# Feed-forward jobs in a three-bank score ring: four jobs a group or three, and where the ring's count starts

## The chip, the cores and the metric

One NeuronCore of a Trainium2 chip runs the whole program. The metric is the device time of one execution in microseconds (us). TensorE is PE in the profile (its weight loads are PEld), VectorE is DVE, ScalarE is ACT, GpSimd is POOL, SyncE is SP. All matrix products leave TensorE into PSUM, which has eight banks of 128 partitions by 512 f32.

## The reference, cut to what matters

```python
xn = layernorm(x)                                   # x: 4 x 1024 x 128
attn: qkv = xn @ W_qkv.T + b_qkv                    # 16 heads of 8
      att = softmax(q @ k.T / sqrt(8)); y = (att @ v) @ W_out.T + b_out
ffn:  q4(.) = blockwise FP4 quantise and dequantise, blocks of 16
      h = silu(q4(xn) @ q4(w_gate).T) * (q4(xn) @ q4(w_up).T)   # 352 wide
      f = q4(h) @ q4(w_down).T
out = x + attn + f
```

The change touches only the last line of the feed-forward part, f, for whose product each 128-token tile of q4(h) is first transposed on TensorE.

## The kernel before, in words

**Stages.** After some 105 us of projections, quantisation and gate/up products, the kernel goes through 16 groups: 4 batches by 4 sets of 4 heads (`GROUPS`, `HG`). A group has 16 steps (`STEPS`): 2 halves of 512 queries by 8 blocks of 128 keys. A step computes four score tiles (L1130, one a head, 128 keys by 512 queries, bf16 parts), four exponentials on ACT from PSUM into `probs` (L960), and the product of the step before with the values, into `obank` (L1171, `weigh`, in two parts of eight f32 passes).

**Row maxima.** The same step also computes scores the other way round (L1094, `row_scores`, into the two double banks `mxbank`) for a later half: PE steps of group G serve the maxima of the second half of G (steps 0 to 3) and of group G+1 (steps 4 to 15). Two L1094 matmuls make one unit of 1024 columns; VectorE reduces it in one instruction (L762). A unit may start when the reduction two units back is done. A step has two units, which I call parts 0 and 1, each being: row matmul, score, row matmul, score, then one part of `weigh`. In step 0 and later the order on PE is that of `group` (L1240 to L1263). Step 1 has no `weigh` in part 0 and both in part 1.

**VectorE's other work in a group** (`group`, L776): the block maxima of h for group G+2 (L718, in step 2), a turn of the maxima (L770, in steps 4 and 12), a reciprocal of h's scales (L724, in step 10) and of the softmax denominators (L774, in step 12).

**The ring.** Score tiles and the feed-forward jobs share three PSUM banks, `bank`. Each takes an entry (`entry`, L72), numbered within the group: 16 x 4 + 4 jobs = 68 (`ENTRIES`). Entry e uses bank e % 3 (`ring`, L211), so the count starts again at each group. ACT empties entries in order and counts them in `probs_ready`. `ring_wait` (L1110) lets PE write entry e when entry e - 3 has been read; as 68 is no multiple of 3, entries 0 and 1 of a group instead wait for entries 66 and 67 of the group before, two entries back. From step 5 of the last group the ring has four banks.

**Feed-forward jobs** (`ffn_job`, L1135 on PE, L963 on ACT). A group does two token tiles, in four jobs at the ends of steps 3, 6, 11 and 14: transpose tile 0 (L1145, three matmuls), product of tile 0 (L1148, three f32 matmuls, six passes in the profile), then the same for tile 1. ACT empties the jobs: a transposed tile to `hqT` (L969, 384 columns), a product to `ffn` (L971, 128 columns). GpSimd adds `ffn` to the residual in the next group (L524), `hq` is double-buffered by groups.

**End of group.** ACT also copies `obank` out after step 0's exponentials (L980, `evacuate`).

Of the kernel before, what the change touches and what calls it, by code (L numbers as in the profile page):

```python
# [9 lines left out]
ACT = mybir.ActivationFunctionType  # L10
# [3 lines left out]
P = 128  # L14
# [12 lines left out]
FT = [(0, 128), (128, 128), (256, 96)]  # L27
# [21 lines left out]
LATE = STEPS - LEAD + 1  # L49
# [9 lines left out]
WSTEPS, XSTEPS = 9, 9  # L59


JOB_STEPS = (3, 6, 11, 14)
ENTRIES = STEPS * HG + len(JOB_STEPS)


def wait(eng, sem, value):

    if not (isinstance(value, int) and value <= 0):
        eng.wait_ge(sem, value)


def entry(s, j):  # L72

    return s * HG + j + sum(t < s for t in JOB_STEPS)


def build(nc, x, wqkv, bqk_in, bv_in, wout, bout, wgate, wup, wdown, out):
# [10 lines left out]
    with ExitStack() as ctx:  # L88
        def sb(name, shape, dt):
            return ctx.enter_context(nc.sbuf_tensor(name, shape, dt))  # L90

        def sem(name):
            return ctx.enter_context(nc.semaphore(name))


        bank = [ctx.enter_context(nc.psum_tensor(f"bank{i}", [P, 512], F32)) for i in range(3)]
# [5 lines left out]
        ident = sb("ident", [P, P], F32)  # L102
# [36 lines left out]
        w_nat = carve("probs", 1, WN)[:, 0, :]  # L139
        w_a, w_b = (carve("probs", 1, WN)[:, 0, :] for i in range(2))  # L140
        wguT = sb("wguT", [P, 2, 3 * P], F32)
        hqT = wguT[:, 0, :]
        wdT = sb("wdT", [P, 3, P], F32)
        amax_w = sb("amax_w", [P, 4, WN // BLOCK], F32)
        amax = sb("amax", [P, 4, CW // BLOCK], F32)
# [11 lines left out]
        hq = sb("hq", [P, CT, FF], F32)  # L157
        ffn = sb("ffn", [P, CT, P], F32)
# [44 lines left out]
        score_psum, probs_ready, pv_done, o_evac, vg_ready = sem("score_psum"), sem("probs_ready"), sem("pv_done"), sem("o_evac"), sem("vg_ready")  # L203
# [7 lines left out]
        def ring(G, e):  # L211

            at = e - entry(LATE, 0)
            if G < GROUPS - 1 or at < 0:
                return bank[e % 3]
            if at % 4 == 3:
                return mxbank[1][:, 512:1024]
            return bank[(entry(LATE, 0) + at % 4) % 3]

        def dens(half, n):  # L220

# [197 lines left out]
        def _(pool):  # L419
# [98 lines left out]
            def add_ffn(G):  # L518


                pool.wait_ge(probs_ready, G * ENTRIES + entry(JOB_STEPS[-1], HG) + 1)
                pool.wait_ge(bias_added, G + 1)
# [332 lines left out]
        def _(act):  # L855
# [97 lines left out]
            def exps(G, s):  # L953

                for j in range(HG):
                    e = entry(s, j)
                    act.wait_ge(score_psum, G * ENTRIES + (e + 1))
                    if j == 0:
                        wait(act, pv_done, G * STEPS + s - PSLOTS + 1)
                    nc.scalar.activation(probs[:, slot(G, s), order(G, s)[j], :], ring(G, e)[:, :], ACT.Exp,  # L960
                                         scale=SCALE).then_inc(probs_ready, 1)

            def ffn_job(G, par, s):  # L963


                e, n = entry(s, HG), JOB_STEPS.index(s)
                act.wait_ge(score_psum, G * ENTRIES + (e + 1))
                if n % 2 == 0:
                    nc.scalar.activation(hqT, ring(G, e)[:, 0:3 * P], ACT.Copy).then_inc(probs_ready, 1)  # L969
                else:  # L970
                    nc.scalar.activation(ffn[:, 2 * par + n // 2, :], ring(G, e)[:, 0:P],  # L971
                                         ACT.Copy).then_inc(probs_ready, 1)

            def evacuate(G):


                last = G == GROUPS - 1
                act.wait_ge(pv_done, G * STEPS + (BT if last else STEPS))
                wait(act, o_out, (G if last else G - 1) * 32)
                nc.scalar.activation(o_e[:, 0 if last else G % 2, :], obank[:, :], ACT.Copy).then_inc(o_evac, 1)  # L980

            def group(G, par, first, last):
                for s in range(STEPS):
                    exps(G, s)
                    if s == 0 and not first:
                        evacuate(G - 1)
                    if last and s == BT + 1:
                        evacuate(G)
                    if s in JOB_STEPS:
                        ffn_job(G, par, s)  # L990
                if last:

                    act.wait_ge(pv_done, GROUPS * STEPS)
                    for n in range(2):
                        cols = slice(n * 256, (n + 1) * 256)
                        nc.scalar.activation(o_e[:, 1, cols], obank[:, cols], ACT.Copy).then_inc(tail_evac, 1)
# [8 lines left out]
        def _(pe):  # L1005
# [104 lines left out]
            def ring_wait(G, e):  # L1110

                at = e - entry(LATE, 0)
                if G == GROUPS - 1 and at == 3:
                    pe.wait_ge(max_read, GROUPS * 32)
                elif G == GROUPS - 1 and at > 3:
                    pe.wait_ge(probs_ready, G * ENTRIES + e - 3)
                else:  # L1120
                    wait(pe, probs_ready, G * ENTRIES + (e - (1, 1, 4)[e] if e < 3 else e - 2))

            def scores(G, par, s, js):

                half, st = s // BT, s % BT
                for j in js:
                    e = entry(s, j)
                    ring_wait(G, e)
                    p, i = order(G, s)[j] % 2, order(G, s)[j] // 2
                    nc.tensor.matmul(ring(G, e)[:, :],  # L1130
                                     kst[64 * p:64 * p + SROWS, par, st // CT, i, st % CT * P:(st % CT + 1) * P],
                                     qst[64 * p:64 * p + SROWS, par, half, i, :],
                                     start=True, stop=True).then_inc(score_psum, 1)

            def ffn_job(G, par, s, tiles):  # L1135


                e, n = entry(s, HG), JOB_STEPS.index(s)
                dst = ring(G, e)
                if n == 0:  # L1140
                    pe.wait_ge(hq_ready, tiles)
                ring_wait(G, e)
                for j, (f0, rows) in enumerate(FT):
                    if n % 2 == 0:
                        m = nc.tensor.transpose(dst[0:rows, j * P:(j + 1) * P],  # L1145
                                                hq[:, 2 * par + n // 2, f0:f0 + rows], ident[:, :])
                    else:
                        m = nc.tensor.matmul(dst[:, 0:P], hqT[0:rows, j * P:(j + 1) * P], wdT[0:rows, j, :],  # L1148
                                             start=(j == 0), stop=(j == 2))
                m.then_inc(score_psum, 1)  # L1150

            def weigh(G, par, s, part, whole=False):
# [87 lines left out]
            def group(G, par, first, last, tiles):  # L1240
                for s in range(STEPS):
                    if s % BT == 0:
                        pe.wait_ge(qrow_in, (G * 2 + s // BT + 1) * 32)

                    if last and s >= LATE:
                        late_step(G, par, s)
                    for part in range(0 if last and s >= LATE else 2):
                        for k in (2 * part, 2 * part + 1):
                            maxima_step(G, par, s, last, (k,))
                            scores(G, par, s, (k,))  # L1250
                        if s == 1:

                            for piece in range(2 * part):
                                weigh(G, par, s - 1, piece)
                        elif s > 0:
                            weigh(G, par, s - 1, part)
                        elif not first:
                            weigh(G - 1, 1 - par, STEPS - 1, part)
                    if s in JOB_STEPS:
                        ffn_job(G, par, s, tiles)  # L1260
                if last:
                    weigh(G, par, STEPS - 1, 0, whole=True)
                    project(CHUNKS - 2, (2, 3))  # L1263
# [54 lines left out]
```

## Time and profile before

| | value |
|---|---|
| median of 3 runs | 790.25 us (789.3 to 790.9) |
| the profiled execution's own time | 790.49 us |
| its span (first to last instruction) | 788.7 us |
| mean granted TensorE clock | 0.967 of full speed; 1.00 in every 44 us window from 168 us on |
| busy over the span | PE 734.2 us (93%), DVE 723.2 (92%), ACT 644.6 (82%), POOL 330.2 (42%) |

The busy time of PE counts overlapping matmuls once, and matmul ends are modelled, so starts are more reliable than ends. In the timeline, instructions of one group that follow each other closely are merged into one line with their count; the first number is the start, the second the time from the first one's start to the last one's end, and the bracket is the idle time of the engine before it and what ended it. Gaps inside a merged line are not shown, but they are in its length.

### The profile page before, as it was taken

The page shows a single profiled execution, that of the slowest core. Times are in us where ns is not written, and L with a number is a line of the kernel's source. Part 1 is how long each engine was busy: PE and PEld are TensorE (multiplying, and loading weights), DVE is VectorE, ACT ScalarE, POOL GpSimd, SP SyncE. Part 2 cuts the span into 40 slices and gives each one's busy share as a digit, 9 for nine tenths or more (in the row PEclk, how much of TensorE's full clock was granted, in tenths as well). Part 3 has the DMA queues.
Part 4 walks back from the last instruction along what each step waited for, and adds up shares of the span by engine and source line. Part 5 has one row for each costly group of instructions (what it writes and reads, how often), then busy time and mean ns, then how long its engine had stood idle before and what let it go on. Part 6 is the DMA issues. An engine that isn't in the chain of part 4 may idle for free.

```text
span 788.7 us, 16959 instructions
## 1 busy us (share of the span) xinstructions
PE 734.2 (93%) x6721; PEld 239.2 (30%) x6721; DVE 723.2 (92%) x829; ACT 644.6 (82%) x1240; POOL 330.2 (42%) x451
## 2 busy tenths in 40 slices
PE   2788868999999999999999999999999999999997
PEld 1455521222222222222222222222222222222344
DVE  6997989899999999999999999999999999999853
ACT  2775720798989898989898989898989898999983
POOL 2000048254545454545454545454545454545100
PEclk9899985799999999999999999999999999999998
DMA  5255430103030303030303230302032303030331
GB/s 154 80 149 192 142 119 14 31 3 68 6 68 6 68 5 67 7 67 6 68 5 68 58 68 5 69 6 67 6 68 59 68 5 69 5 68 5 83 96 54
DMA packets 52815, 44.37 MB, mean 56 GB/s; under 512 B 20064, under 2 KB 41840, under 8 KB 52736
## 3 DMA queue, kind: packets, MB, share of 16 engines
q1 hardware_dynamic: 52736, 43.29, 22.5%
q8 instruction: 53, 0.87, 0.5%
q14 instruction: 26, 0.21, 0.1%
HBM read 20.14 MB, written 23.09 MB: 55 GB/s over the span
## 4 chain that ended last, share of the span: by engine, by line
PE 58%; DVE 35%; DMA 2%; SPq 2%; ACT 2%; issue 1%; ACTq 0%; DVEq 0%
DVE mx L762 26%; PE obank L1171 23%; PE mxbank L1094 23%; PE bank L1148 3%; PE bank L1130 2%; PE bank L1145 2%; SPq L313 2%; DVE amax_h L718 2%; DMA stacks_dram<-qk_p 1%; PE mxbank L1206 1%; DVE late L696 1%; PE mxbank L1060 1%; DVE stats L587 1%; PE mxbank L1062 1%; DVE amax_h L724 1%
## 5 line engine op out<-in xcount | busy, mean ns | idle before, releaser
L762 DVE TENSOR_REDUCE mx<-mxbank 128x1 f32<-128x1024 f32 x512 | 588.6, 1210 | 24.8 <-PE mxbank L1094 23.6
L960 ACT ACTIVATE probs<-bank 128x512 f32<-128x512 f32 x1013 | 547.1, 598 | 31.5 <-PE bank L1130 23.4
L1094 PE MATMUL mxbank<-kst,qst 48*128 48x512 bf16 x1024 | 319.1, 393 | 18.6 <-DVE mx L762 16.0
L1171 PE MATMUL obank<-probs,v_g 128*32 128x256 f32 (+1 forms) x4000 | 322.4, 397 | 0.0
L1130 PE MATMUL bank<-qst,kst 51*128 51x512 bf16 x1013 | 310.8, 384 | 1.3 <-ACT probs L960 0.8
L1171 PEld LDWEIGHTS obank<-probs,v_g 128*32 128x32 f32 x4000 | 80.6, 108 | 200.3 <-issue 119.3
L1094 PEld LDWEIGHTS mxbank<-kst,qst 48*128 48x128 bf16 x1024 | 57.2, 94 | 226.6 <-DVE mx L762 153.0
L538 POOL TENSOR_TENSOR mrow<-mxT,zero 128x32 bf16<-128x32 f32 x32 | 8.0, 251 | 245.7 <-DVE mxT L770 245.7
L442 POOL TENSOR_SCALAR late<-late 128x704 f32<-128x704 f32 x96 | 72.5, 778 | 2.7
L1130 PEld LDWEIGHTS bank<-qst,kst 51*128 51x128 bf16 x1013 | 59.1, 94 | 23.7 <-ACT probs L960 22.6
L448 POOL TENSOR_SCALAR amax_h<-amax_h 128x44 f32<-128x44 f32 x16 | 5.8, 363 | 91.2 <-DVE amax_h L718 90.0
L1060 PE MATMUL mxbank<-wguT,late 128*128 128x352 f32 x64 | 27.4, 513 | 3.7 <-ACT late L916 3.5
L1148 PE MATMUL bank<-wdT,wguT 128*128 128x128 f32 (+1 forms) x192 | 29.7, 291 | 0.0
L922 ACT ACTIVATE probs<-mxbank 128x352 f32<-128x352 f32 x32 | 14.1, 458 | 18.1 <-PE mxbank L1062 18.0
L1148 PEld LDWEIGHTS bank<-wdT,wguT 128*128 128x128 f32 (+1 forms) x192 | 23.8, 190 | 12.4 <-ACT probs L960 12.4
L466 POOL TENSOR_TENSOR late<-late 128x704 f32<-128x704 f32 x16 | 26.8, 1677 | 1.3
L468 POOL TENSOR_TENSOR late<-late 128x704 f32<-128x704 f32 x16 | 26.9, 1679 | 1.3
L485 POOL TENSOR_TENSOR late<-late 128x704 f32<-128x704 f32 x16 | 26.8, 1678 | 1.3
L483 POOL TENSOR_TENSOR late<-late 128x704 f32<-128x704 f32 x16 | 26.8, 1675 | 1.3
L867 ACT ACTIVATE wdT<-obank 128x128 f32<-128x128 f32 (+1 forms) x3 | 0.6, 274 | 32.0 <-PE obank L1023 32.0
L439 POOL TENSOR_SCALAR late<-late 128x704 f32<-128x704 f32 x32 | 24.7, 773 | 2.4
L1062 PE MATMUL mxbank<-wguT,late 128*128 128x352 f32 x64 | 25.6, 484 | 0.0
(124 smaller groups left out, 513.7 us busy)
## 6 DMA issues: line engine op xcount, KB each, us to landing
stacks_dram<-qk_p SPq DMA_DIRECT2D x96, 128.0 KB
qst<-stacks_dram SPq DMA_DIRECT2D x32, 192.0 KB, 4.1
kst<-stacks_dram SPq DMA_DIRECT2D x32, 192.0 KB, 4.6
o_dram<-o_e SPq DMA_DIRECT2D x15, 256.0 KB, 3.0
o_dram<-o_e SPq DMA_DIRECT2D x15, 224.0 KB, 3.4
x_all<-in_x SPq DMA_DIRECT2D x4, 512.0 KB, 5.6
out_y<-h_all SPq DMA_DIRECT2D x7, 256.0 KB, 3.1
rowmax_dram<-mrow SPq DMA_DIRECT2D x96, 8.0 KB
```

Of the source, the lines that this page charges most:

```text
L442: return nc.gpsimd.tensor_scalar(t, t, 1.0, by, ALU.mult, ALU.add)
L466: nc.gpsimd.tensor_tensor(h_a, h_a, h_4, ALU.subtract).then_inc(h_step, 1)
L468: nc.gpsimd.tensor_tensor(h_4, h_4, h_2, ALU.subtract).then_inc(h_step, 1)
L483: nc.gpsimd.tensor_tensor(h_2, h_2, h_4, ALU.add).then_inc(h_step, 1)
L762: nc.vector.tensor_reduce(mx[:, half, col:col + 1], mxbank[n % 2][:, :], AX_X, ALU.max).then_inc(max_read, 1)
L960: nc.scalar.activation(probs[:, slot(G, s), order(G, s)[j], :], ring(G, e)[:, :], ACT.Exp, scale=SCALE).then_inc(probs_ready, 1)
L1060: nc.tensor.matmul(mxbank[k % 2][:, 0:FF], xqT[:, c % 2, k * P:(k + 1) * P], wguT[:, 0, 0:FF], start=True, stop=True)
L1062: nc.tensor.matmul(mxbank[k % 2][:, 512:512 + FF], xqT[:, c % 2, k * P:(k + 1) * P], wguT[:, 1, 0:FF], start=True, stop=True).then_inc(gat ...
L1094: m = nc.tensor.matmul(mxbank[n % 2][:, s * 512:(s + 1) * 512], qst[64 * p:64 * p + KROWS, par, half, i, t * P:(t + 1) * P], kst[64 * p:64 ...
L1130: nc.tensor.matmul(ring(G, e)[:, :], kst[64 * p:64 * p + SROWS, par, st // CT, i, st % CT * P:(st % CT + 1) * P], qst[64 * p:64 * p + SROW ...
L1148: m = nc.tensor.matmul(dst[:, 0:P], hqT[0:rows, j * P:(j + 1) * P], wdT[0:rows, j, :], start=(j == 0), stop=(j == 2))
L1171: m = nc.tensor.matmul(obank[32 * k:32 * k + 32, cols], v_g[:, par, i:i + 2, :].rearrange("p a b -> p (a b)"), probs[:, slot(G, s), k, col ...
```

## The change

Three jobs a group instead of four. Step 3 transposes tile 0, step 7 transposes tile 1, step 11 does both products into 256 columns of one bank, and ACT empties them with one instruction. `hqT` now is both halves of `wguT`, one for each tile. `ENTRIES` is 67. The bank of an entry is counted through the groups, (G * ENTRIES + e) % 3, and every entry waits for the entry three back.

```diff
-JOB_STEPS = (3, 6, 11, 14)
+JOB_STEPS = (3, 7, 11)
...
-        hqT = wguT[:, 0, :]
+        hqT = wguT
...
             if G < GROUPS - 1 or at < 0:
-                return bank[e % 3]
+                return bank[(G * ENTRIES + e) % 3]
             if at % 4 == 3:
                 return mxbank[1][:, 512:1024]
-            return bank[(entry(LATE, 0) + at % 4) % 3]
+            return bank[(G * ENTRIES + entry(LATE, 0) + at % 4) % 3]
...
-                if n % 2 == 0:
-                    nc.scalar.activation(hqT, ring(G, e)[:, 0:3 * P], ACT.Copy).then_inc(probs_ready, 1)
+                if n < 2:
+                    nc.scalar.activation(hqT[:, n, :], ring(G, e)[:, 0:3 * P], ACT.Copy).then_inc(probs_ready, 1)
                 else:
-                    nc.scalar.activation(ffn[:, 2 * par + n // 2, :], ring(G, e)[:, 0:P],
-                                         ACT.Copy).then_inc(probs_ready, 1)
+                    nc.scalar.activation(ffn[:, 2 * par:2 * par + 2, :].rearrange("p n c -> p (n c)"),
+                                         ring(G, e)[:, 0:2 * P], ACT.Copy).then_inc(probs_ready, 1)
...
-                    wait(pe, probs_ready, G * ENTRIES + (e - (1, 1, 4)[e] if e < 3 else e - 2))
+                    wait(pe, probs_ready, G * ENTRIES + e - 2)
...
-                for j, (f0, rows) in enumerate(FT):
-                    if n % 2 == 0:
+                if n < 2:
+                    for j, (f0, rows) in enumerate(FT):
                         m = nc.tensor.transpose(dst[0:rows, j * P:(j + 1) * P],
-                                                hq[:, 2 * par + n // 2, f0:f0 + rows], ident[:, :])
-                    else:
-                        m = nc.tensor.matmul(dst[:, 0:P], hqT[0:rows, j * P:(j + 1) * P], wdT[0:rows, j, :],
-                                             start=(j == 0), stop=(j == 2))
+                                                hq[:, 2 * par + n, f0:f0 + rows], ident[:, :])
+                else:
+                    for t in range(2):
+                        for j, (f0, rows) in enumerate(FT):
+                            m = nc.tensor.matmul(dst[:, t * P:(t + 1) * P], hqT[0:rows, t, j * P:(j + 1) * P],
+                                                 wdT[0:rows, j, :], start=(j == 0), stop=(j == 2))
                 m.then_inc(score_psum, 1)
```

## Rows read from the trace of the kernel before

**Rows 1.** Busy time of each engine in one group's length, group 2 to 3.

```profile
222.60:262.20 39.60, 38.82 (x406) 11.05 (x402) 38.13 (x38) 36.28 (x71) 20.04 (x27) 1.00 0.17 38
```

**Rows 2.** The chain that ended last over two groups, by line.

```profile
by line: DVE mx L762 32.2%; PE mxbank L1094 29.1%; PE obank L1171 26.5%; PE bank L1148 3.8%; DVE amax_h L718 2.6%; PE bank L1130 2.4%; PE bank L1145 2.1%; DVE amax_h L724 0.7%; issue 0.7%
```

**Rows 3.** The page's costliest group: busy us, mean ns of one | idle before, releaser.

```profile
L762 DVE TENSOR_REDUCE mx<-mxbank 128x1 f32<-128x1024 f32 x512 | 588.6, 1210 | 24.8 <-PE mxbank L1094 23.6
```

**Rows 4.** Timeline of PE in group 4, steps 3 to 11 (start, length).

```profile
310.98 0.55 PE L1145 MATMUL bank<-ident,hq 128*128 128x128 f32 x3
311.46 0.39 PE L1094 MATMUL mxbank<-kst,qst 48*128 48x512 bf16 x1
...
317.22 0.38 PE L1094 MATMUL mxbank<-kst,qst 48*128 48x512 bf16 x1
...
318.10 0.93 PE L1148 MATMUL bank<-wdT,wguT 128*128 128x128 f32 x6
318.96 0.39 PE L1094 MATMUL mxbank<-kst,qst 48*128 48x512 bf16 x1
...
319.19 0.38 PE L1094 MATMUL mxbank<-kst,qst 48*128 48x512 bf16 x1
...
329.31 0.38 PE L1094 MATMUL mxbank<-kst,qst 48*128 48x512 bf16 x1
```

**Rows 5.** Timeline of DVE in group 4, the merged reductions of steps 4 to 15.

```profile
312.25 6.83 DVE L762 TENSOR_REDUCE mx<-mxbank 128x1 f32<-128x1024 f32 x6
319.61 8.01 DVE L762 TENSOR_REDUCE mx<-mxbank 128x1 f32<-128x1024 f32 x7 [0.52 <-PE mxbank L1094]
...
327.87 3.41 DVE L762 TENSOR_REDUCE mx<-mxbank 128x1 f32<-128x1024 f32 x3
...
331.54 6.83 DVE L762 TENSOR_REDUCE mx<-mxbank 128x1 f32<-128x1024 f32 x6
338.81 7.05 DVE L762 TENSOR_REDUCE mx<-mxbank 128x1 f32<-128x1024 f32 x6 [0.45 <-PE mxbank L1094]
```

**Rows 6.** Timeline of the weight loads of one product job.

```profile
337.30 0.74 PEld L1148 LDWEIGHTS bank<-wdT,wguT 128*128 128x128 f32 x6 [0.41 <-ACT probs L960]
```

**Rows 7.** Timeline of all engines at the start of group 5.

```profile
340.61 0.38 PE L1094 MATMUL mxbank<-kst,qst 48*128 48x512 bf16 x1
...
340.85 0.39 PE L1130 MATMUL bank<-qst,kst 51*128 51x512 bf16 x1
...
343.07 0.38 PE L1094 MATMUL mxbank<-kst,qst 48*128 48x512 bf16 x1
...
343.14 0.60 ACT L980 ACTIVATE o_e<-obank 128x512 f32<-128x512 f32 x1
...
344.29 0.39 PE L1130 MATMUL bank<-qst,kst 51*128 51x512 bf16 x1
...
346.25 1.23 DVE L762 TENSOR_REDUCE mx<-mxbank 128x1 f32<-128x1024 f32 x1 [0.39 <-PE mxbank L1094]
```

**Rows 8.** What ACT spends on the jobs, 300 to 344 us, by form.

```profile
L969 ACT ACTIVATE wguT<-bank 128x384 f32<-128x384 f32 x2 | 1.0, 490 | 0.3 <-PE bank L1145 0.3
...
L971 ACT ACTIVATE ffn<-bank 128x128 f32<-128x128 f32 x2 | 0.6, 278 | 1.1 <-PE bank L1148 1.1
```

**Rows 9.** Timeline of DVE in groups 0 and 14, after their product jobs.

```profile
161.27 8.01 DVE L762 TENSOR_REDUCE mx<-mxbank 128x1 f32<-128x1024 f32 x7 [0.56 <-PE mxbank L1094]
...
180.48 4.79 DVE L762 TENSOR_REDUCE mx<-mxbank 128x1 f32<-128x1024 f32 x4 [0.53 <-PE mxbank L1094]
...
714.92 11.40 DVE L762 TENSOR_REDUCE mx<-mxbank 128x1 f32<-128x1024 f32 x10 [0.63 <-PE mxbank L1094]
...
733.97 7.05 DVE L762 TENSOR_REDUCE mx<-mxbank 128x1 f32<-128x1024 f32 x6 [0.56 <-PE mxbank L1094]
```

**Rows 10.** Timeline of PE late in the last group, without maxima.

```profile
751.63 0.83 PE L1148 MATMUL bank<-wdT,wguT 128*128 128x128 f32 x6
752.39 0.39 PE L1130 MATMUL bank<-qst,kst 51*128 51x512 bf16 x2
```

## The prediction

> **What bounds the kernel now.** First I read the busy time of each engine over one group's length. A group takes 39.6 us, in which PE is busy 38.8, DVE 38.1 and ACT 36.3, at full clock [rows 1]. Two engines are nearly full, so the question is how they are coupled. The chain of waits says it: it changes over and over between DVE's reductions (L762, 32.2%) and PE's matmuls (L1094, L1171), and both jobs stand in it, L1148 with 3.8% and L1145 with 2.1% [rows 2]. ACT is hardly in it. The page's group of reductions says what a late PE costs: DVE stood idle 24.8 us before them, 23.6 of it for L1094 [rows 3].
>
> Then I read the timelines of PE and DVE side by side in one group. PE needs 1.107 us a unit when nothing holds it: the second row matmul at 317.22 belongs to a unit begun at 316.99, five units after 311.46 [rows 4]. DVE needs 1.131: seven reductions in 8.01, the last 1.21 long, are 6.80/6 [rows 3, 5]. So DVE is the slower by 0.024 a unit, and PE is held back by it, but only two banks deep. A reduction can start 0.41 after its second row matmul at the earliest (319.19 to 319.61). Where PE has been held back, it starts 0.76 after it: the last of the three at 327.87 starts at 327.87 + 3.41 - 1.21 = 330.07, its row matmul at 329.31 [rows 4, 5]. The difference, **0.35 us, is all the slack** that PE can have. Each job takes from it; each unit gives 0.024 back, and so does extra work of DVE. When a job is longer than the slack, DVE stands still for the rest, and that lengthens the group. The time of a group is DVE's work plus these stalls.
>
> **The stalls of a group now.** (1) Step 6: the last reduction before it starts at 312.25 + 6.83 - 1.21 = 317.87, 0.65 after its row matmul: slack 0.24. The product job takes 0.86 (318.10 to 318.96). DVE's next start, due at 319.00, comes at 319.61: stall 0.61 [rows 4, 5]. (2) Step 14 likewise: the reduction of 331.54 + 6.83 - 1.21 = 337.16 should be followed at 338.29 and is at 338.81: stall 0.52 [rows 5]. (3) Start of the group: six reductions take 7.05 where five intervals and one duration are 5 x 1.131 + 1.21 = 6.87: 0.17 with the small loss behind it. Its cause: the score at 340.85 should come with its row matmul at 340.61 but waits 0.24 for the ring [rows 5, 7]. (4) Step 1: the reduction after the one at 344.65 comes at 346.25, 1.60 later instead of 1.13: 0.47. Its cause is that ACT copies `obank` out (343.14), so the score at 344.29 waits for the exponential behind it [rows 7]. The transposes (0.48, 310.98 to 311.46) cause no stall, as both stand where slack is full and DVE has other work.
>
> **The change, part by part.**
>
> *Job at step 6 removed.* The slack of 0.24 lives on. Stall (1) goes: -0.61.
>
> *Transposes of tile 1 moved to the end of step 7.* Two more units make the slack 0.29; the job costs 0.48, a unit returns 0.02: a new stall of 0.17, and 0.01 of loss behind it: +0.18. By step 11 the slack is full again, because DVE's reciprocal comes in step 10 (the three reductions at 327.87 show 0.76 for the last; I take the same).
>
> *The two products as one job at step 11, in place of 0.48 of transposes.* Its length is the term that no row shows. One job of six passes takes 0.866 to the next row matmul. Its loads lie 0.11 apart: six take 0.74, each 0.18 to 0.19 long, and 0.55/5 = 0.11 [rows 6]. Hence about 0.31 is paid once for getting in and out, and six more passes add 0.67 at 0.112, the spacing before rounding: **1.54 us**. The bound from above out of the same rows is two whole jobs, 1.73; the bound from below, if the passes streamed without their loads, is not under 0.87 plus the 0.27 that one pass lasts. I take 1.54, as the spacing is measured inside such a job. Then: the last row matmul of step 11 is at 329.31, the next second one at 329.31 + 1.107 + 1.54 = 331.96, and the reduction at 332.37 instead of 331.54: 0.83 later [rows 4, 5]. DVE's reciprocal and turn are hidden in the wait. The six reductions behind them take 6.83 now where 6.87 is the rule, as the turn overlaps the first [rows 5]; that 0.04 is lost, and 0.01 is the small loss behind a stall: +0.88 in all.
>
> The Trainium skill ("TensorE: Matmul & The Clock Gate", Part 3, The mechanism) states that weight loads overlap matmuls in flight only where the row groups differ, and its section on LDWEIGHTS puts a load of 128 columns at 107 ns. All these passes use the same rows, so by the page each would cost load and stream, 107 + 56 ns: an estimate from its figures is 12 x 0.163 + 0.2 = 2.16 us for the job, and the sum would be 2.6 us slower than before. The spacing of 0.11 [rows 6] speaks against that rule here.
>
> *Job at step 14 removed.* Stall (2) goes with its 0.01 behind: -0.53 to -0.54. What is more, PE comes to the group's start with slack: from zero at step 12, 0.035 and then nine units of 0.024 make 0.25 at the reduction whose row matmul is 343.07 now, where it is 0.03 now.
>
> *Banks counted through the groups.* The second score of a group now waits for the second last exponential of the group before, not the last. That one is done an exponential earlier, and the wait seen is only 0.24 [rows 7], less than an exponential takes: it is gone. Stall (3) goes: -0.175.
>
> *Step 1.* ACT still copies `obank` behind step 0's exponentials, and the score still waits. But ACT follows PE, and PE is 0.25 - 0.03 = 0.22 further ahead of DVE, so the wait ends 0.22 sooner as DVE sees it: stall (4) goes from 0.47 to 0.25: -0.22. Bounds: 0 (all stays) and 0.47 (all goes).
>
> *ACT.* Two evictions of 0.28 become one of 256 columns, between 0.28 and 0.49 long [rows 8]. ACT idles 3.3 us a group, and the entry that needs this bank comes a whole unit later, so neither gain nor loss; without that cover it would be 0.2 a group. *POOL and SP*: no instruction is added or moved on either. POOL's addition of `ffn` stands in the next group, after a wait for step 11's entry instead of step 14's, both long past; only the last one is on its own at the end, and earlier. The copy of the transposed tile at step 3 now writes one half, read at step 11: no wait is added.
>
> **Sum.** A regular group: -0.61 + 0.18 + 0.88 - 0.54 - 0.175 - 0.22 = -0.485. Groups 1 to 13: -6.3. Group 0 has no start to gain; its stalls are about as regular ([0.56] and [0.53] idle before the reductions [rows 9], 0.64 and 0.61 as stalls), and at step 12 it has no reciprocal to hide, so the long job costs 0.08 more: -0.65 + 0.21 + 0.96 - 0.62 = -0.1. Group 14 lacks DVE's extra work at steps 2 and 10, and has less slack: stalls of 0.71 and 0.64 go [rows 9], 0.28 and 1.05 come by the steps above, with the start -0.39: -0.4. Group 15 gains its start, -0.4; from step 5 it has no maxima and PE sets the pace, two jobs of 0.76 to 0.77 [rows 10] become one of 0.77 + 0.67: -0.1. Together -7.3. The profiled execution took 790.49 us (span 788.7 and 1.8 around it), so 783.2 by its own clock; it stands 0.24 above the median of the runs, hence 783.1.
>
> **The rivals.**
>
> *B, the long job costs two whole ones* (1.73). For it: each product ends an accumulation, and the second tile starts a new one in the same bank. Against it: the loads inside a job don't slow at its second and third product. 0.195 x 16 = 3.1 more: 786.3.
>
> *C, the renumbering frees nothing*, because ACT is late at a group's start for other reasons. For it: ACT does have its copy there. Against: the wait seen is before the copy. The start would then gain 0.15 from slack alone, not 0.39: 15 x 0.245 = 3.7 more, 786.9.
>
> *D, slower: loads fall out of overlap in the long job.* The place is step 11, where PE's block has nothing between its passes. Each load itself lasts 0.19 [rows 6] and they overlap by nearly half. If from the seventh on, or throughout, each waits for the last, the job is 12 x 0.19 + 0.2 = 2.5 us, and every microsecond beyond slack is stall: 0.96 x 16 = 15.4 more, 798.6. It decides from a job of 1.54 + 0.46 = 2.0 us on, above which the change loses. The page's rule above is a milder form of it, with its own estimate. Against both stands the even spacing now.
>
> *E, the change moves stalls only*, the pace being set by something that I misread, such as the row maxima's way through memory: 790. Against it: nearly all idle time before the reductions is put down to PE [rows 3], and the slack account above leaves nothing over: 32 x 1.131 = 36.2, extra work of DVE 1.6, stalls 1.8, together 39.6.
>
> **How the numbers follow.** Forecast 0.80, B 0.08, C 0.05, D 0.04 (the page's form included), E 0.03. The forecast's own bounds are 781.4 (step 1 gains more, 0.34 instead of 0.22) to 784.8 (step 1 gains half). The range that leaves out no more than 2 in 10 reaches over B: 781.4 to 786.5. A measurement of this kernel can tell about 0.2% (1.6 us) from no change. Faster 0.93, the same 0.03, slower 0.04.
>
> **What would show it.** In the profile after: a group of 39.10 us; L1148 as twelve passes, 1.54 to the next row matmul; DVE idle before its reductions once after step 7 (stall 0.17), once after step 11 (about 1.0), none after step 14; no wait of the second score of a group; the step 1 interval at 1.38. It would be wrong if the block is over 1.6, if the start's waits stay, or if the new long gap makes ACT or PE late in step 12, which the next score's wait for ACT would show.

## The result, and the profile after

The changed kernel took 781.32 us (median of 6 runs, 781.01 to 782.88) against 789.11 for the kernel before (6 runs, 788.74 to 790.9): ratio 0.9902, 95% interval 0.9888 to 0.9916. The forecast was 783.1, range 781.4 to 786.5. So the sign is right and the size nearly (7.2 us forecast from the median shown, 7.8 measured), and the value lies 0.08 us below the range. The profiled execution took 782.88 us (span 781.1), where its own sum said 783.2.

The busy time of two groups after, as [rows 1]:

```profile
221.80:260.90 39.10, 38.17 (x410) 10.88 (x402) 38.05 (x39) 36.04 (x69) 20.04 (x27) 1.00 0.17 36
260.90:300.00 39.10, 38.17 (x410) 10.88 (x402) 38.06 (x39) 36.05 (x69) 20.05 (x27) 1.00 0.18 37
```

DVE does 38.05 us in a window of 39.10, where it did 38.13 in 39.60. PE has lost 0.65 of busy time, and is no nearer to being full than before. The chain over 300 to 390 us, as [rows 2]:

```profile
by line: DVE mx L763 37.0%; PE mxbank L1095 27.2%; PE obank L1173 26.7%; PE bank L1150 3.4%; PE bank L1145 2.7%; DVE amax_h L719 2.6%; PE bank L1130 1.0%; issue 0.5%
```

DVE's share rose from 32.2% to 37.0%, and the scores (L1130), whose ring wait stood at a group's start, fell from 2.4% to 1.0%. What answers to [rows 5], DVE's reductions in one group and the start of the next:

```profile
310.34 14.93 DVE L763 TENSOR_REDUCE mx<-mxbank 128x1 f32<-128x1024 f32 x13
325.19 0.42 DVE L725 RECIPROCAL amax_h<-amax_h 128x44 f32<-128x44 f32 x1
325.52 3.42 DVE L763 TENSOR_REDUCE mx<-mxbank 128x1 f32<-128x1024 f32 x3
328.86 0.34 DVE L775 RECIPROCAL rden<-den 128x32 f32<-128x32 f32 x1
329.12 0.15 DVE L771 STREAM_TRANSPOSE mxT<-mx 128x32 f32<-128x32 f32 x1
330.02 13.66 DVE L763 TENSOR_REDUCE mx<-mxbank 128x1 f32<-128x1024 f32 x12 [0.76 <-PE mxbank L1095]
343.86 1.23 DVE L763 TENSOR_REDUCE mx<-mxbank 128x1 f32<-128x1024 f32 x1 [0.17 <-PE mxbank L1095]
```

The reader is to see three things. The line at 310.34 has no break where step 6 had one; thirteen reductions at 1.131 with the 0.04 that the turn's overlap saves take 14.74 (12 x 1.131 + 1.21 - 0.04), and here they take 14.93: the new stall of 0.17 behind step 7's transposes is inside. The stall behind the long job stands at 330.02. And the next line runs from step 12 of one group into step 1 of the next, twelve reductions in 13.66 (11 x 1.131 + 1.21 = 13.65 and 0.01 behind a stall): neither step 14 nor the group's start costs anything any more. The last row is the stall left in step 1: 343.86 comes 1.38 after the reduction before it, which starts at 330.02 + 13.66 - 1.20 = 342.48.

The long job on PE, and its weight loads, as [rows 4, 6]:

```profile
366.94 1.60 PE L1150 MATMUL bank<-wdT,wguT 128*128 128x128 f32 x12
368.48 0.39 PE L1095 MATMUL mxbank<-kst,qst 48*128 48x512 bf16 x1
```

```profile
366.94 1.41 PEld L1150 LDWEIGHTS bank<-wdT,wguT 128*128 128x128 f32 x12 [0.41 <-ACT probs L961]
```

1.54 us from its start to the next row matmul; loads (1.41 - 0.19)/11 = 0.11 apart, the same as in the six-pass job. And the group's start, as [rows 7]:

```profile
338.46 0.38 PE L1095 MATMUL mxbank<-kst,qst 48*128 48x512 bf16 x1
338.47 0.38 PE L1130 MATMUL bank<-qst,kst 51*128 51x512 bf16 x1
...
340.75 0.60 ACT L981 ACTIVATE o_e<-obank 128x512 f32<-128x512 f32 x1
...
341.48 0.39 PE L1095 MATMUL mxbank<-kst,qst 48*128 48x512 bf16 x1 [0.43 <-DVE mx L763]
...
341.71 0.38 PE L1095 MATMUL mxbank<-kst,qst 48*128 48x512 bf16 x1
341.90 0.39 PE L1130 MATMUL bank<-qst,kst 51*128 51x512 bf16 x1
```

The first two rows are the place of the old wait, the group's second score: it now comes with its row matmul, where it came 0.24 behind it (340.61 and 340.85 in [rows 7]). Step 1's fourth score, in the last two rows, still comes 0.19 behind its row matmul at 341.71; before, it was 344.29 against 343.89, 0.40.

### The profile page after: what moved, and what is told of

It is laid out like the page before. It is cut to its first block, busy times and chain, and to the rows that moved or that the text cites. A ratio compares the mean times of both kernels' runs of the same rounds, so it can differ in the third digit from the quotient of the medians.

```text
span 781.1 us, 16943 instructions
## 1 busy us (share of the span) xinstructions
PE 724.4 (93%) x6721; PEld 236.0 (30%) x6721; DVE 723.0 (93%) x829; ACT 641.1 (82%) x1224; POOL 330.3 (42%) x451
## 4 chain that ended last, share of the span: by engine, by line
PE 55%; DVE 38%; SPq 2%; DMA 2%; ACT 2%; issue 1%; ACTq 0%; DVEq 0%
DVE mx L763 29%; PE obank L1173 23%; PE mxbank L1095 22%; PE bank L1150 3%; PE bank L1145 2%; SPq L314 2%; DVE amax_h L719 2%; PE bank L1130 1%; DMA stacks_dram<-qk_p 1%; PE mxbank L1208 1%; PE mxbank L1061 1%; DVE late L697 1%; DVE stats L588 1%; PE mxbank L1063 1%; DVE h_all L712 1%
## 5 line engine op out<-in xcount | busy, mean ns | idle before, releaser
L1130 PE MATMUL bank<-qst,kst 51*128 51x512 bf16 x1013 | 308.1, 384 | 0.9 <-ACT probs L961 0.8
L1130 PEld LDWEIGHTS bank<-qst,kst 51*128 51x128 bf16 x1013 | 57.9, 94 | 16.1 <-ACT probs L961 14.9
L1150 PE MATMUL bank<-wdT,wguT 128*128 128x128 f32 (+1 forms) x192 | 25.6, 283 | 0.0
L530 POOL COPY v_g<-v_all 128x288 f32<-128x288 f32 x16 | 7.2, 451 | 41.3 <-PE obank L1173 41.3
```

What stands on the lines that cost most here:

```text
L1130: nc.tensor.matmul(ring(G, e)[:, :], kst[64 * p:64 * p + SROWS, par, st // CT, i, st % CT * P:(st % CT + 1) * P], qst[64 * p:64 * p + SROW ...
L1150: m = nc.tensor.matmul(dst[:, t * P:(t + 1) * P], hqT[0:rows, t, j * P:(j + 1) * P], wdT[0:rows, j, :], start=(j == 0), stop=(j == 2))
```

## The experiments

The theory is the slack account of the prediction: DVE sets the pace, and a job on PE costs what it takes beyond its slack. The main rival, W in the expectations, is that only the work on PE counts, wherever it stands: for the change itself it gives nearly the same sum (0.2 us a group for merging and 0.24 for the wait), so the two must be told apart by moving work without changing it.

All lengths of a group below are taken the same way: from DVE's first reduction of group 2 to that of group 12, divided by ten. That leaves out what precedes the groups and what follows them. "Ratio" is the mean time over that of the kernel before in the same rounds, with its 95% interval; it can differ a little from the ratio of the medians. The "account" of a run is the length that the slack account gave for it before it was built.

**The changed kernel again**, with five rounds.

> The changed kernel itself, beside the kernel before in the same rounds. Slack account (DVE sets the pace, a job on PE costs what exceeds its slack): 7.6 us below the kernel before, as the two profiled executions had it (788.7 and 781.1), and a group of 39.09. If the last 0.34 us of that came from TensorE's clock in the tail and not from the change, the difference in a pair of profiles may be 7.3 to 7.6, and the steady groups still 39.09. Rival: the change is worth less or more on another chip; then the group's length differs from 39.09.

Median 782.5 us against 789.08 (17 runs, 788.16 to 791.14), ratio of the means 0.9907 (0.9893 to 0.9922), which is 7.3 us. The group is 39.09 in both profiles of it. The medians alone are only 6.6 us apart, where the first rounds had 7.8. The executions of the changed kernel explain such jumps: all twelve on record lie either at 781.01 to 781.43 or at 782.26 to 783.11, six in each, and a median of six goes with the side that has more of them.

**The bank count alone.**

```diff
-                return bank[e % 3]
+                return bank[(G * ENTRIES + e) % 3]
...
-                    wait(pe, probs_ready, G * ENTRIES + (e - (1, 1, 4)[e] if e < 3 else e - 2))
+                    wait(pe, probs_ready, G * ENTRIES + e - 2)
```

> The kernel before with the banks counted through the groups, its four jobs kept. Slack account: the stall of 0.17 at a group's second score goes, its slack of 0.1 carries into step 1, whose interval shrinks from 1.60 to 1.53: 0.25 a group, 39.33, 3.7 us faster than before. Rival C (the renumbering frees nothing): 0, 39.58. Rival W (only PE's work counts, wherever it stands): the wait of 0.24 is removed, 3.6 us.

785.3 us, ratio 0.9947 (0.9934 to 0.9960); group 39.34, step 1 interval 1.53. Rival C falls: half of the change's gain is the renumbering. The gap between slack account and rival W is too small here to tell them apart.

**The old waits put back into the changed kernel.**

```diff
-                    wait(pe, probs_ready, G * ENTRIES + e - 2)
+                    wait(pe, probs_ready, G * ENTRIES + (e - 1 if e < 2 else e - 2))
```

> The changed kernel with its bank count, but the first two entries of a group wait for the entry two back, as before the change. Slack account: the 0.24 wait returns, of which slack now takes all but 0.02; but PE's lead is gone, so the step 1 interval returns to 1.60: +0.25 a group, 39.34, 3.8 us above the changed kernel. Rival C: no difference. If slack alone hid the wait and ACT's copy did not follow PE: +0.02 a group, 0.4 us.

784.69 us, ratio 0.9944 (0.9930 to 0.9959); group 39.34, step 1 interval 1.60. So the wait costs 0.25 though slack hides it where it stands: it takes PE's lead, and the lead is missed one step later, behind ACT's copy.

**Three jobs without the renumbering.**

```diff
-                return bank[(G * ENTRIES + e) % 3]
+                return bank[e % 3]
...
-                    wait(pe, probs_ready, G * ENTRIES + e - 2)
+                    wait(pe, probs_ready, G * ENTRIES + (e - (0, 3, 3)[e] if e < 3 else e - 2))
```

> Three jobs as in the changed kernel, but the banks counted within each group; as 67 mod 3 is 1, a group's first score then waits for the very last exponential before it. Slack account: that wait is about 0.47, slack takes 0.2 of it, step 1 keeps most of its stall: 39.56 a group, +0.46, so 7.0 us above the changed kernel and about 0.6 below the kernel before. Rival W (work alone): merging still saves 0.2 a group, so 3 us below the kernel before or, with the longer wait counted, the same as before.

788.89 us, ratio 0.9993 (0.9983 to 1.0003); group 39.55. With the count per group the three jobs are worth nothing: 67 leaves a remainder that makes the group's first score wait for the last exponential.

```profile
339.64 0.39 PE L1095 MATMUL mxbank<-kst,qst 48*128 48x512 bf16 x1
340.10 0.39 PE L1130 MATMUL bank<-qst,kst 51*128 51x512 bf16 x1
```

These are PE's rows at a group's start in this kernel: the score comes 0.46 behind its row matmul. Rival W's expectation left both outcomes open, so this run doesn't tell it apart.

**The two products as two jobs again.**

```diff
-JOB_STEPS = (3, 7, 11)
+JOB_STEPS = (3, 7, 11, 14)
+JOB_KINDS = ((0, 0), (0, 1), (1, 0), (1, 1))
...
-                    for t in range(2):
-                        for j, (f0, rows) in enumerate(FT):
-                            m = nc.tensor.matmul(dst[:, t * P:(t + 1) * P], hqT[0:rows, t, j * P:(j + 1) * P],
+                    for j, (f0, rows) in enumerate(FT):
+                        m = nc.tensor.matmul(dst[:, 0:P], hqT[0:rows, t, j * P:(j + 1) * P],
```

(ACT's copies likewise by kind and tile.)

> The changed kernel with the two products as two jobs again, at steps 11 and 14 (transposes at 3 and 7, banks counted through). Slack account: the job at 11 stalls DVE 0.16, the one at 14 0.71, together 0.87 against 0.83 for the merged one, and PE comes to the group's start with 0.15 less slack, which gives 0.14 back in step 1: 39.29 a group, 2.9 us above the changed kernel. Rival B (a merged job costs two whole ones): no difference but for the slack at the start, 0 to 1 us.

784.31 us, ratio 0.9936 (0.9921 to 0.9952); group 39.29, 0.20 above the changed kernel. Merging is worth what it saves on PE, one way into and out of a job (1.73 - 1.54 = 0.19); the account also has the second job's place, step 14, in it. Rival B falls.

**The product job one step earlier.**

```diff
-JOB_STEPS = (3, 7, 11)
+JOB_STEPS = (3, 7, 10)
```

> The changed kernel with the product job one step earlier, at 10 instead of 11, same work. Slack account: DVE has no extra work between steps 7's transposes and 10's end but the reciprocal, which now falls under the wait; the stall is 1.11 instead of 0.83 though the start of the group gains 0.12: 39.19, 1.5 us slower than the changed kernel. Rival W (PE's work alone counts): no difference.

783.48 us, ratio 0.9929 (0.9913 to 0.9945); group 39.27, 0.18 above the changed kernel with the same work; the account had 0.10. The product's stall is as expected: 327.92 stands 2.17 after 325.75, where 1.08 is the interval without it.

```profile
325.75 1.16 DVE L763 TENSOR_REDUCE mx<-mxbank 128x1 f32<-128x1024 f32 x1
327.92 2.35 DVE L763 TENSOR_REDUCE mx<-mxbank 128x1 f32<-128x1024 f32 x2 [1.02 <-PE mxbank L1095]
```

The missing 0.08 is in step 1, whose interval is 1.32 and not 1.25. PE has its full lead in steps 13 to 15, but starts the first unit of the group 0.08 later than that lead would let it. The profile puts this wait down to "issue", that is to nothing it shows, and what it is was not tested.

**The same three jobs, placed where DVE has other work.**

```diff
-JOB_STEPS = (3, 7, 11)
+JOB_STEPS = (2, 3, 10)
```

> The same three jobs at steps 2, 3 and 10: the transposes stand where DVE does 0.80 of extra work (block maxima of h) and where it turns the maxima. Slack account: no stall from either transposition, 0.88 from the products, 0.12 in step 1: 38.79 a group, 4.5 us faster than the changed kernel. Rival W: no difference.

778.96 us, ratio 0.9867 (0.9852 to 0.9881); group 38.88. By the account 38.79; the same 0.08 is missing in step 1 as in the run before (interval 1.32). Rival W falls here: the work on PE is the same as in the changed kernel, and the group is 0.21 shorter.

```profile
308.10 14.75 DVE L763 TENSOR_REDUCE mx<-mxbank 128x1 f32<-128x1024 f32 x13
...
325.06 2.36 DVE L763 TENSOR_REDUCE mx<-mxbank 128x1 f32<-128x1024 f32 x2 [0.80 <-PE mxbank L1095]
```

Thirteen reductions in 14.75, without the 0.17 of the changed kernel's step 7; the only break left in a group but for step 1 is the product's.

**Four jobs in four such places.** The kinds as in the split above, in the order transposes, product, transposes, product.

```diff
-JOB_STEPS = (3, 7, 11)
+JOB_STEPS = (2, 3, 10, 11)
+JOB_KINDS = ((0, 0), (1, 0), (0, 1), (1, 1))
```

> Four jobs again, each tile's product one job after its transposes, at steps 2, 3, 10 and 11, banks counted through. Slack account: stalls of 0.24 at step 4, 0.34 at step 12 and 0.25 in step 1, and nothing else: 38.70 a group, 5.9 us faster than the changed kernel, though PE does 0.2 us a group more. Rival W: 0.2 a group slower than the changed kernel, 3 us. Rival A (evictions on ACT count): slower too.

777.88 us, ratio 0.9858 (0.9840 to 0.9877); group 38.70, as expected. PE has more work than in the changed kernel, and the group is 0.39 shorter. Against the run with the bank count alone, which has the same four jobs in the same order at 3, 6, 11 and 14, it is 0.64 shorter (39.34 to 38.70), and nothing but their places differs. That settles it between work and slack.

**ACT's copy of obank one exponential later.**

```diff
-                    exps(G, s)
-                    if s == 0 and not first:
+                    if s == 1 and not first:
+                        exps(G, s, (0,))
                         evacuate(G - 1)
+                        exps(G, s, range(1, HG))
+                    else:
+                        exps(G, s)
```

> The changed kernel with ACT's copy of obank put behind the first exponential of step 1 instead of ahead of it. Theory (the 0.25 left in step 1 is the fourth score waiting for an exponential that stands behind the copy): the score no longer waits, the weigh behind it starts 0.17 earlier, the step 1 interval falls from 1.38 to about 1.21; 38.92 a group, 2.6 us faster than the changed kernel. Rival (the double weigh of step 1 itself makes the stall): no gain, or a loss, as the weigh waits for the copy.

779.16 us, ratio 0.9881 (0.9863 to 0.9898); group 38.95, step 1 interval 1.24 (expected 38.92 and 1.21). So 0.14 of the 0.25 left in step 1 was the score behind the copy, and 0.10 stays. An estimate of what stays: the two weighs in one part take 1.07 where one takes 0.64 (for eight passes, elsewhere in the same timeline), 0.43 more, and slack covers 0.35 of it, which leaves 0.08. The rival, that the double weigh makes the stall, thus seems right for this rest; no run moved a weigh. In the trace the fourth score comes with its row matmul, and the copy ends ahead of the two weighs:

```profile
338.99 0.59 ACT L981 ACTIVATE o_e<-obank 128x512 f32<-128x512 f32 x1
...
339.33 0.38 PE L1098 MATMUL mxbank<-kst,qst 48*128 48x512 bf16 x1
339.33 0.38 PE L1133 MATMUL bank<-qst,kst 51*128 51x512 bf16 x1
...
339.68 1.07 PE L1176 MATMUL obank<-probs,v_g 128*32 128x256 f32 x16
```

**Both of the last two together**, the fastest kernel of this study.

> Four jobs at steps 2, 3, 10 and 11, banks counted through, and the copy of obank behind the first exponential of step 1. Slack account: 38.70 - 0.17 = 38.53 a group; 1.06 x 15 = 15.8 us faster than the kernel before, 8.4 faster than the changed one. If the two edits compete for the same slack: 38.70, nothing more than four jobs alone.

774.28 us (773.76 to 775.71), ratio 0.9818 (0.9802 to 0.9834); group 38.56. The two gains add.

```profile
306.47 14.80 DVE L764 TENSOR_REDUCE mx<-mxbank 128x1 f32<-128x1024 f32 x13 [0.16 <-PE mxbank L1100]
...
325.52 14.91 DVE L764 TENSOR_REDUCE mx<-mxbank 128x1 f32<-128x1024 f32 x13 [0.25 <-PE mxbank L1100]
```

The idle time that the profile shows before DVE's reductions is 0.16 and 0.25 in a group, in place of [rows 5]'s 0.52 and 0.45 and the group start's 0.39 [rows 7]. The 0.10 in step 1 is still there, inside the merged line at 325.52 (interval 1.24).

**The product job twice as long.**

```diff
-                    for t in range(2):
+                    for t in (0, 1, 0, 1):
```

> The changed kernel with the product job's twelve passes done twice in one job. Slack account with passes 0.112 apart: the job is 2.89 long, all of the added 1.34 is stall: 40.44 a group, 21.5 us above the changed kernel. Rival D (in a long job the weight loads fall out of their overlap and a pass costs 0.16 to 0.19): 1.9 to 2.3 a job, 31 to 37 us. If DVE's work ahead took part of it: less than 21.

803.5 us, ratio 1.0185 (1.0166 to 1.0204); group 40.43, 1.34 above the changed kernel: twelve more passes at 0.112. Rival D falls, up to 24 passes. DVE's row says where they go:

```profile
334.51 13.67 DVE L763 TENSOR_REDUCE mx<-mxbank 128x1 f32<-128x1024 f32 x12 [2.09 <-PE mxbank L1095]
```

Idle 2.09 instead of 0.76: 1.33 more, all of the added length.

**The product job half as long.** The second tile's product is left out, so its residual lacks the feed-forward term.

```diff
-                    for t in range(2):
+                    for t in range(1):
```

> The changed kernel with the product of the second tile left out of the job (its residual gets no feed-forward term), six passes of 0.87 instead of twelve. Slack account: 0.67 less stall, 0.16 instead of 0.83: 38.42 a group, 10.8 us below the changed kernel. Rival B (a merged job costs two whole ones): 0.87 less, 13.9 us.

770.31 us, ratio 0.9765 (0.9751 to 0.9779); group 38.42, 0.67 below the changed kernel, as expected.

The group's length, beside its account where one was given:

```
kernel                         group   account
before                         39.58   39.6
changed (two profiles)         39.09   39.10
bank count alone               39.34   39.33
old waits put back             39.34   39.34
three jobs, count per group    39.55   39.56
two product jobs, 11 and 14    39.29   39.29
products at 10                 39.27   39.19
jobs at 2, 3, 10               38.88   38.79
four jobs at 2, 3, 10, 11      38.70   38.70
copy of obank later            38.95   38.92
four jobs and later copy       38.56   38.53
24 passes                      40.43   40.44
6 passes                       38.42   38.42
```

## Why the prediction was right or wrong, point by point

- **What bounds the kernel** (DVE, plus what each job on PE takes beyond 0.35 us of slack): right. Placement alone moves the group by 0.18 to 0.64 at the same work on PE.
- **Job at step 6 removed** and **job at step 14 removed**: both stalls are gone, as the unbroken lines at 310.34 and 330.02 show.
- **Transposes at step 7**: the interval there is 1.295 in the unrounded starts, 0.165 of stall for 0.17.
- **The two products as one job**: 1.54, and 0.83 of stall with 0.05 behind. Twenty-four and six passes confirm the spacing. The Trainium skill's rule that weight loads overlap matmuls in flight only where the row groups differ ("TensorE: Matmul & The Clock Gate", Part 3, The mechanism) would have made the job 2.16 us long by the prediction's estimate; twelve loads 0.11 apart, each 0.19 long, on the same rows (the last chunk of each product on 96 of them), go against it here.
- **Banks counted through the groups**: the wait is gone. That it is worth 0.25 a group is shown from both sides.
- **Step 1**: 1.38 measured and 1.38 forecast. The cause that I gave, ACT's copy, is right for a part: with the copy moved the interval is 1.24, so 0.10 of the stall has another cause, which the prediction did not name (by the estimate above, the double weigh).
- **Group 0 and group 14**: from the first reduction of group 0 to that of group 15, the change took 594.98 (736.24 - 141.26) to 588.02 (729.38 - 141.36): 6.96 less, where the terms say 0.1 + 6.3 + 0.4 = 6.8.
- **The last group after its step 5**: mis-sized. I took two product jobs at 0.766 becoming one at 0.766 + 0.672, 0.1 less. Measured: nothing. The transposes of its step 3 begin 7.26 earlier than before (737.94 against 745.20), and the last block of `weigh` begins 7.27 earlier (768.95 against 776.22). A job stands behind the projection's matmuls there, whose own way out (about 0.1, 751.08 to 751.63 with a job behind, and 0.64 with a score behind) is saved by each job; so a job taken away saves 0.67, not 0.77.
- **The end of the kernel**: not forecast. The last six matmuls ran 0.34 us faster in this profile than in that of before, as told below, and nothing in the change does that. It is luck, and it is 0.34 of the 7.6 us between the two profiles.
- **The base and the range**: this is the step that failed. I set the sum against one execution and the median of three runs (790.25), took the bounds out of the terms of the sum alone (781.4 to 784.8), and put the spread from one execution to the next at nothing. More runs of the kernel before, with nothing changed, have medians of 789.11 (6 runs) and 789.08 (17 runs, 788.16 to 791.14). That is 1.1 to 1.2 of the 1.8 us by which the forecast is too high. Another 0.15 is a slip: 7.3 less than 790.25 is 782.95, not 783.1. The other 0.5 is the sum, 7.3 where 7.8 was measured. Between the two profiles it is 7.6: 0.16 more than the terms in groups 0 to 14 and 0.34 at the end, less the 0.1 of the last group that did not come and 0.1 by which the groups began later. The 0.2 from there to 7.8 is not explained.

Told against its own base, the change was forecast as 0.9910 and measured as 0.9902 and 0.9907. That the value fell just outside the range has chance in it too: four of these six executions lie at 781.01 to 781.43, and over the twelve on record the median is 781.85, inside. The low end is also a little too high by its own terms: 0.12 more in step 1 over 15 groups is 1.8, hence 781.3 from 783.1, or 781.15 from 782.95. Group by group the mechanism held, 39.09 for 39.10; what failed is the base that it was taken from.

Where the spread lies is shown by the profiles: the kernel's part before the groups is not the same length in each execution. The first reduction of maxima starts here in the kernel before, the changed one and the one with the old waits put back:

```profile
109.35 3.42 DVE L762 TENSOR_REDUCE mx<-mxbank 128x1 f32<-128x1024 f32 x3
```

```profile
109.45 3.41 DVE L763 TENSOR_REDUCE mx<-mxbank 128x1 f32<-128x1024 f32 x3
```

```profile
107.03 4.63 DVE L763 TENSOR_REDUCE mx<-mxbank 128x1 f32<-128x1024 f32 x4
```

Over the 14 profiles of this study it goes from 107.0 to 109.5, in code that none of them touches. Both profiles compared here had it late, so their difference (7.6 us) is little disturbed. Some 1.7 of the 2.4 us is TensorE's clock, as the last section shows. The rest was not traced to a cause.

## What to carry to other kernels

Where two engines with a short queue between them are both nearly full, the queue's slack is what counts: take from the trace how long after its data the consumer starts at the earliest and at the latest, and charge each block of other work on the producer with what it takes beyond that. Blocks of work belong next to the consumer's own other work; here moving the four jobs took 0.64 us off a group, more than the 0.49 of the whole change. A ring whose entries per round are no multiple of its banks must be counted through the rounds, or its first waits get stricter. And a range for an absolute time needs the spread of the kernel's own executions in it, over more than three runs, beside the bounds of the terms.

## What the runs showed of the hardware

TensorE's clock before the groups differs between executions. In the profiles of before and after it was granted in full (1.00) from 40 to 70 us and fell soon behind that; in that of the old waits put back it stayed. These are the windows from 72 to 74 us of the three, in that order (the third figure from the end is the granted clock):

```profile
72.00:74.00 2.00, 2.00 (x4) 1.11 (x4) 0.66 (x3) 0.46 (x1) 0.00 (x0) 0.50 0.54 192
```

```profile
72.00:74.00 2.00, 2.00 (x5) 1.21 (x4) 0.48 (x3) 0.46 (x1) 0.00 (x0) 0.50 0.54 185
```

```profile
72.00:74.00 2.00, 2.00 (x7) 1.07 (x6) 1.30 (x3) 0.89 (x3) 0.00 (x0) 1.00 0.54 181
```

The same eight gate and up matmuls of one block took 4.16 us there before (70.68 to 74.84) and 4.16 after (70.79 to 74.95), and 2.47 with the clock at 1.00 (70.05 to 72.52): 1.69 of the 2.3 and 2.4 us by which the two began their groups later. PE had idled 1.57 us ahead of that block in the two, and 1.44 in the third. So some 1.7 us of the spread is shown to be the clock. Seven other profiles had it at 0.50 to 0.60 from 40 to 42 us instead, and began their groups at 107.5 to 109.0; why it falls in one execution and not in another was not tested.

TensorE's clock in the tail differs between executions too, and with it the end. PE waits there while DVE normalises the last heads: 1.89 and 0.97 us in the last 4 us before the last six matmuls, in every profile that I name here. The mean granted clock over the two microseconds that hold these matmuls was 0.59 before and 0.69 after, a mixture of the levels 1.2 GHz (0.50) and 2.4 GHz (1.00):

```profile
784.00:786.00 2.00, 1.65 (x6) 1.36 (x6) 0.61 (x2) 0.00 (x0) 0.00 (x0) 0.59 0.22 62
```

```profile
776.70:778.70 2.00, 1.31 (x6) 1.02 (x6) 0.93 (x3) 0.00 (x0) 0.00 (x0) 0.69 0.20 59
```

The six matmuls took 1.65 of busy time there and 1.31 here. In the second profile of the changed kernel they took 1.65 again at 0.50, and in that of the four jobs 0.93 at 1.00. From the last reduction to the end, the four jobs took 42.9 us, and the same four jobs with the later copy, whose six matmuls took 1.65, took 43.6: up to 0.7 us of a run is decided there, by nothing that the change does.
